# Products of a recommendation tower: one pass over 128 partitions, or two row tiles of 64

### Which function is being tuned?

```python
e = jnp.stack([tbl_f[ids[:, f]] for f in range(26)], axis=1)      # (1024, 26, 32)
x1 = jnp.einsum('bik,bjk,hij->bhk', e, e, W1) + b1[None, :, None]
x2 = jnp.einsum('bik,bjk,hij->bhk', x1, e, W2) + b2[None, :, None]
z = jnp.sum(jnp.concatenate([x1, x2], axis=1), axis=-1)           # (1024, 256)
h = jnp.concatenate([z, dense_ctx], axis=1)
h = jnp.maximum(h @ W_top1 + b_top1, 0.0)
h = jnp.maximum(h @ W_top2 + b_top2, 0.0)
return h @ W_top3
```

### What does the change do?

Each slot's matmul over 128 partitions becomes two, one over partitions 0 to 63 and one over 64 to 127. Each of them has a block-diagonal operand for its own two groups (54 columns instead of 108) and writes a bank of its own. A fill covers eight slots and two banks instead of four slots and one bank, and the ring holds two such pairs of banks. The copy out of PSUM takes both banks at once, 864 elements in place of 432; its innermost dimension is now the 27 fields, which lie 512 bytes apart in `prod`, where before it was four adjacent columns. `bd` is filled by ScalarE alone: for each of the two places within a row tile one copy over all 128 partitions, scaled by a column of ones and zeros (`group_is`), so that the zeros are written along with the values.

```diff
+ROW_TILES = 2
+BY_TILE = NG // ROW_TILES
+TILE_ROWS = P // ROW_TILES
...
-PER = 4
+PER = 8
 FILLS = NS // PER
 NFILL = 2 * FILLS
 RING = 4
+BUFFERS = RING // ROW_TILES
+FILLED = PER * BY_TILE * NJ
...
-        bd = [sb(f"bd{i}", [P, NS, NJ, NG]) for i in range(2)]
+        bd = [sb(f"bd{i}", [P, NS, BY_TILE, NJ]) for i in range(2)]
...
-        ring = [psum(f"ring{i}") for i in range(RING)]
+        ring = ctx.enter_context(nc.psum_tensor("ring", [P, RING, 512], F32))
...
-                first = isinstance(t, int) and t == 0
-                if x == 1 and not first:
-
-                    for g in range(BD_BY_SCALAR, NG):
-                        last = nc.vector.tensor_copy(bd_part(par, 1, g), own_fields(1)[K * g:K * g + K])
-                    last.then_inc(bd_by_vector, 1)
-
...
-            def fill_block_diagonal(x, t, par, g0=0, g1=NG):
+            def fill_block_diagonal(x, t, par):
 
                 act.wait_ge(xe_ready[x], t + 1)
-                for g in range(g0, g1):
-                    last = copy(bd_part(par, x, g), xe_part(x, g))
+                for i in range(BY_TILE):
+                    last = nc.scalar.mul(bd[par][:, :, i, FIRST_SLOT[x]:FIRST_SLOT[x] + SETS[x]], xe_fields(x),
+                                         group_is[:, i:i + 1])
                 if x == 1:
                     last.then_inc(bd_ready, 1)
...
-                    x = m // FILLS
+                    x, q, b = m // FILLS, m % FILLS, m % BUFFERS * ROW_TILES
                     act.wait_ge(fills, fills_before(t) + (m + 1))
-                    bank = tile_bank(t, m)[:, 0:PER * NJ * NG].rearrange("r (u j g) -> r u j g", g=NG, j=NJ)
-                    columns = slice(m % FILLS * PER, m % FILLS * PER + PER)
-                    copy(prod[0:ROWS[x], x, :, :].rearrange("r j (s g) -> r s j g", g=NG)[:, columns],
-                         bank[0:ROWS[x]]).then_inc(emptied_s, 1)
+                    columns = slice(q * PER * BY_TILE, (q + 1) * PER * BY_TILE)
+                    copy(prod[0:ROWS[x], x, :, :].rearrange("r j (h c) -> r h c j", h=ROW_TILES)[:, :, columns],
+                         ring[0:ROWS[x], b:b + ROW_TILES, 0:FILLED].rearrange("r h (c j) -> r h c j", j=NJ)
+                         ).then_inc(emptied_s, 1)
...
-                        pe.wait_ge(emptied_s, emptied_s_at(t, m - RING))
+                        pe.wait_ge(emptied_s, emptied_s_at(t, m - BUFFERS))
                     for u in range(PER):
-                        s = m % FILLS * PER + u
-                        mm = pe.matmul(tile_bank(t, m)[0:ROWS[x], u * NJ * NG:(u + 1) * NJ * NG],
-                                       pairs[:, s, ROW0[x]:ROW0[x] + ROWS[x]],
-                                       bd[par][:, s].rearrange("p j g -> p (j g)"), start=True, stop=True)
+                        s, c = m % FILLS * PER + u, u * BY_TILE * NJ
+                        for h in range(ROW_TILES):
+                            k = slice(TILE_ROWS * h, TILE_ROWS * h + TILE_ROWS)
+                            mm = pe.matmul(ring[0:ROWS[x], m % BUFFERS * ROW_TILES + h, c:c + BY_TILE * NJ],
+                                           pairs[k, s, ROW0[x]:ROW0[x] + ROWS[x]],
+                                           bd[par][k, s].rearrange("p i j -> p (i j)"), start=True, stop=True)
                     mm.then_inc(fills, 1)
```

More of the change, by code:

```diff
@@ L158 @@
 RING = 4
+BUFFERS = RING // ROW_TILES
+FILLED = PER * BY_TILE * NJ
+assert FILLED <= 512
 VT_OF_W1 = block_runs((VT_ONE[0], NVT))
@@ L192, in vt_run @@
     return VT_LATER[n - ADDED_FILL0] if ADDED_FILL0 <= n < TILE1 else None
-BD_BY_SCALAR = 2
 def fills_before(t):
@@ L243, in dlrm_kernel @@
         b2k = sb("b2k", [P, 1])
-        zero = sb("zero", [P, 1])
+        group_is = sb("group_is", [P, BY_TILE])
         row_ids = sb("row_ids", [P, CHUNKS], I32)
@@ L284, in dlrm_kernel @@
         ident_ready = sem("ident_ready")
-        cleared_vec = sem("cleared_vec")
-        ones_set = sem("ones_set")
+        groups_cleared, groups_set = sem("groups_cleared"), sem("groups_set")
         ids_ready = [sem(f"ids_ready{i}") for i in range(2)]
@@ L297, in dlrm_kernel @@
         picked = sem("picked")
-        zero_ready, bd_cleared = sem("zero_ready"), sem("bd_cleared")
         w1_folded = sem("w1_folded")
@@ L309, in dlrm_kernel @@
         bd_ready = sem("bd_ready")
-        bd_by_vector = sem("bd_by_vector")
         b2_scaled = sem("b2_scaled")
@@ L332, in ring_of @@
         def ring_of(n):
-            return ring[n % RING]
-        def tile_bank(t, m):
-            return ring_of((PRE if isinstance(t, int) and t == 0 else TILE1) + m)
+            return ring[:, n % RING, :]
         def weight_part(n):
@@ L349, in dlrm_kernel, with xe_fields @@
         last_h2_ps = (h2_ps, h1_ps)
[L351 to L357, removed]
+        def xe_fields(x):
+            return xe[:, :, XE0[x]:XE0[x] + SETS[x]]
         def own_fields(x):
@@ L462, in copy_ids @@
                 nc.vector.tensor_copy(ids_now[par][:], ids_sb[:, bass.ds(t, 1), :]).then_inc(ids_ready[par], 1)
-            nc.vector.memset(zero[:], 0.0).then_inc(zero_ready, 1)
             nc.vector.memset(pairs[:, :, ONE:ONE + 1], 1.0)
-            nc.vector.memset(bd[0][:], 0.0).then_inc(cleared_vec, 1)
+            nc.vector.memset(group_is[:], 0.0)
+            for par in range(2):
+                last = nc.vector.memset(bd[par][:, :, :, ONE_SLOT:ONE_SLOT + 1], 0.0)
+            last.then_inc(groups_cleared, 1)
             nc.vector.memset(w1s[:, ONE_A:AW], 0.0)
@@ L471, in _ @@
                 copy_ids(t, t)
[L473 to L479, removed]
+            dve.wait_ge(groups_cleared, 1)
+            for g in range(NG):
+                k, i = slice(K * g, K * g + K), g % BY_TILE
+                nc.vector.memset(group_is[k, i:i + 1], 1.0)
+                for par in range(2):
+                    last = nc.vector.memset(bd[par][k, :, i, ONE_SLOT:ONE_SLOT + 1], 1.0)
+            last.then_inc(groups_set, 1)
             def split_tables():
@@ L531, in _ @@
                                   ).then_inc(w1_spare, 1)
-            dve.wait_ge(bd_cleared, 1)
-            set_ones(1)
             dve.wait_ge(rows_counted, 1)
@@ L772, in last_mlp @@
                     act.wait_ge(last_h1_done, c + 1)
-                    nc.scalar.activation(h1_sb[:, c, :], ring[c][:, 0:P], ACT.Relu,
+                    nc.scalar.activation(h1_sb[:, c, :], ring[:, c, 0:P], ACT.Relu,
                                          bias=bt1_sb[:, c:c + 1]).then_inc(last_h1_out, 1)
@@ L809, in tile @@
                 if not last:
-                    fill_block_diagonal(1, t + 1, 1 - par, 0, BD_BY_SCALAR)
+                    fill_block_diagonal(1, t + 1, 1 - par)
                 empty_z(t)
@@ L817, in _ @@
             act.dma_start(columns_sb[:], columns).then_inc(mlp_in, 16)
-            act.wait_ge(zero_ready, 1)
-            copy(bd[1][:].rearrange("p s j g -> p (s j g)"), zero[:].broadcast_to([P, NS * NJ * NG])).then_inc(bd_cleared, 1)
             for j in range(NF):
@@ L829, in _ @@
             nc.scalar.mul(b2k[:], b2_sb[:], float(K)).then_inc(b2_scaled, 1)
-            act.wait_ge(ones_set, 2 * NG)
+            act.wait_ge(groups_set, 1)
             fill_block_diagonal(0, 0, 0)
@@ L843, in early_slot @@
             def early_slot(n):
-                if n >= RING:
+                if ADDED_FILL0 <= n < ADDED_FILL0 + RING:
+                    pe.wait_ge(emptied_s, ADDED_FILL0)
+                elif n >= RING:
                     pe.wait_ge(emptied_s, n - RING + 1)
@@ L855, in products @@
                         pe.wait_ge(bd_ready, t + 1)
-                        if not (isinstance(t, int) and t == 0):
-                            pe.wait_ge(bd_by_vector, t)
                     if isinstance(t, int) and t == 0:
-                        early_slot(PRE + m)
+                        pe.wait_ge(emptied_s, PRE + max(m + 1 - BUFFERS, 0))
                     else:
-                        pe.wait_ge(emptied_s, emptied_s_at(t, m - RING))
+                        pe.wait_ge(emptied_s, emptied_s_at(t, m - BUFFERS))
                     for u in range(PER):
-                        s = m % FILLS * PER + u
-                        mm = pe.matmul(tile_bank(t, m)[0:ROWS[x], u * NJ * NG:(u + 1) * NJ * NG],
-                                       pairs[:, s, ROW0[x]:ROW0[x] + ROWS[x]],
-                                       bd[par][:, s].rearrange("p j g -> p (j g)"), start=True, stop=True)
+                        s, c = m % FILLS * PER + u, u * BY_TILE * NJ
[4 more added lines that the diff above has]
+                                           bd[par][k, s].rearrange("p i j -> p (i j)"), start=True, stop=True)
                     mm.then_inc(fills, 1)
@@ L945, in last_mlp @@
                 for c in range(C1):
-                    layer1_of_dense(ring[c][:, 0:P], c, NT - 1, start=True)
+                    layer1_of_dense(ring[:, c, 0:P], c, NT - 1, start=True)
```

(8 more changed lines are left out.)

### Where does the old version spend its time?

How to read it: one execution, slowest core, us unless ns; L and a number is a source line. 1 busy time by engine, 2 the same in 40 slices (tenths; PEclk the granted TensorE clock), 3 DMA queues, 4 the chain that set the end, 5 groups by cost and what they waited for, 6 DMA issues and landing times. The chain is left out here.

```text
span 263.3 us, 6079 instructions
## 1 busy us (share of the span) xinstructions
PE 234.1 (89%) x2277; PEld 220.1 (84%) x2277; DVE 172.3 (65%) x392; ACT 157.5 (60%) x293; POOL 169.6 (64%) x175
## 2 busy tenths in 40 slices
PE   0799608977999999998999999989999999999986
PEld 0456308976999899998999899979998999899985
DVE  7976989999890789078906991599259915950000
ACT  5366873739657465747674766476647664766313
POOL 2787777787777777777777777777777777100000
PEclk9999965999999999999999999999999999999999
DMA  7942100213312330233123312321332123002200
GB/s 255 358 170 59 15 12 14 48 36 61 67 24 59 71 67 15 68 68 71 12 68 66 68 14 67 66 67 15 68 65 63 18 67 62 18 2 54 55 8 1
DMA packets 16337, 16.21 MB, mean 62 GB/s; under 512 B 5577, under 2 KB 13801, under 8 KB 16194
## 3 DMA queue, kind: packets, MB, share of 16 engines
q1 hardware_dynamic: 9746, 11.82, 16.1%
q0 software_dynamic: 5376, 2.76, 8.0%
q10 hardware_dynamic: 1200, 1.43, 1.6%
HBM read 10.03 MB, written 0.00 MB: 38 GB/s over the span
## 5 line engine op out<-in xcount | busy, mean ns | idle before, releaser
L445 POOL DMA_INDIRECT emb<-in_tbl,ids_now x168 | 168.8, 1005 | 54.9 <-issue 50.9
L865 PE MATMUL ring<-bd,pairs 128*91 128x108 f32 (+1 forms) x1024 | 100.1, 260 | 13.3 <-issue 10.0
L865 PEld LDWEIGHTS ring<-bd,pairs 128*91 128x91 f32 (+1 forms) x1024 | 98.0, 168 | 14.9 <-issue 14.8
L722 ACT ACTIVATE prod<-ring 91x432 f32<-91x432 f32 (+1 forms) x128 | 67.4, 529 | 30.3 <-PE ring L865 29.8
L576 DVE TENSOR_TENSOR pairs<-own,xe 128x896 f32<-128x896 f32 (+1 forms) x64 | 54.1, 913 | 0.3
L722 ACT ACTIVATE bd<-xe 32x416 f32<-32x416 f32 x50 | 48.3, 966 | 9.5 <-DVE xe L554 7.9
L879 PE MATMUL z_ps<-prod,vt 128*128 128x128 f32 x416 | 49.7, 277 | 1.9 <-DMA extra_sb<-prod 1.1
L879 PEld LDWEIGHTS z_ps<-prod,vt 128*128 128x128 f32 x416 | 47.6, 192 | 3.8 <-issue 2.2
L509 DVE TENSOR_REDUCE emb<-h_ps 128x160 f32<-128x480 f32 x8 | 5.2, 656 | 51.1 <-PE h_ps L904 43.2
L501 DVE TENSOR_SCALAR chosen<-ids_across,row_of 125x640 bf16<-125x640 int32 x64 | 31.7, 566 | 0.0
L1027 PE MATMUL ring<-w1s,w2t 128*128 128x365 f32 x52 | 19.8, 539 | 8.9 <-DVE w1s L530 8.4
(11 more groups left out here) (68 smaller groups left out, 158.3 us busy)
## 6 DMA issues: line engine op xcount, KB each, us to landing
emb<-in_tbl,ids_now POOLq DMA_INDIRECT x168
ids_across<-in_picked_ids SPq DMA_DIRECT2D x8, 320.0 KB, 3.7
extra_sb<-prod SPq DMA_DIRECT2D x24, 78.0 KB
prod<-prod SPq DMA_DIRECT2D x8, 175.5 KB
w2t<-in_L_rec_W SPq DMA_DIRECT2D x1, 1216.0 KB, 10.5
cross_sb<-prod SPq DMA_DIRECT2D x72, 6.5 KB
prod<-prod SPq DMA_DIRECT2D x8, 143.0 KB
wt_sb<-in_W_top SPq DMA_DIRECT2D x2, 512.0 KB, 12.6
```

The lines of the kernel that those rows point to most:

```text
L445: pool.indirect_dma_start(out=emb[par][:, K * f:K * f + K], out_offset=None, in_=tables[f][:, :], in_offset=bass.IndirectOffsetOnAxis(ap=i ...
L722: return nc.scalar.activation(dst, src, ACT.Copy)
L865: mm = pe.matmul(tile_bank(t, m)[0:ROWS[x], u * NJ * NG:(u + 1) * NJ * NG], pairs[:, s, ROW0[x]:ROW0[x] + ROWS[x]], bd[par][:, s].rearrang ...
```

### How fast was the old version?

| | |
|---|---|
| median of 3 runs | 266.04 us (265.53 to 268.8) |
| the profiled execution's own time | 265.31 us |
| its span in the trace | 263.3 us |
| TensorE matmul busy (PE) | 234.1 us, 89% |
| TensorE weight load busy (PEld) | 220.1 us, 84% |
| VectorE busy (DVE) | 172.3 us, 65% |
| ScalarE busy (ACT) | 157.5 us, 60% |
| GpSimd busy (POOL) | 169.6 us, 64% |
| granted TensorE clock, mean | 0.981 |

### What was predicted before the run?

The prediction took TensorE to set the time, its products staying near 12.3 us a tile: 266 us, plus 15 of waits for slower copies, minus 3 of waits for the masked copies, gives 278 us, range 260 to 340.

### Did it help?

The edit cost 5.2% of the run time.

The changed kernel took 280.66 us (median; 280.35 to 281.46) against 266.54 us of the kernel before on the same chip: 1.0522 times as long, with a 95% interval of 1.0449 to 1.0595. Some executions of a kernel run some per cent longer at a lower granted clock; the times and ratios here leave them out, and the one profile taken of such an execution, in the experiment that keeps TensorE at work, is read for its first tile alone.

The account below looks back on a forecast made before the run.

Parts of the forecast that it names:

- TensorE's products would stay near 12.3 us a tile: Steady tile: weight loads side by side in two row tiles keep products near 12.3 us; likelier than doubling, two to one.
- a copy of 864 elements, written one float at a time, would take 1.85 us: ScalarE's copy out of PSUM: 864 single-float writes at the old block-diagonal copy's pace, 14.8 us a tile instead of 8.5.
- TensorE would wait for these copies 1.5 to 2 us a tile, 15 us in all: TensorE's products: eight slots take about 1.5 us, so with two pairs of banks TensorE waits, about 15 us over eight tiles.
- the masked copies would save about 3 us of waits for the block-diagonal buffer: Filling `bd`: four copies near 0.6 us a tile instead of eight; only TensorE's waits go, about 3 us in all.
- the sum itself: Whole kernel: 266 + 15 (waits for copies) - 3 (waits for masked copies) = 278 us.
- the copy term: TensorE's waits for the slower copies out of PSUM: about 15 us over eight tiles.
- The rival in which everything overlaps and the time falls to 220 us: Products: loads and matmuls overlap, strided copy keeps old pace, six us a tile go; faster by over 2% had 0.17.

### Why was the prediction right, and which terms of its sum were not?

The forecast was 278 us, slower by 12; measured were 280.66 us, slower by 14 us (1.0522 of the kernel before). The main cause is the copy out of PSUM with its new order of writing: with the same copies writing contiguously, and nothing else changed, the kernel took 269.1 us, 11.6 us less. The rest is the first tile at half clock, which the forecast didn't have: with products over the whole array in the first tile alone the kernel took 276.7 us, 4 us less.

- That TensorE's products would stay near 12.3 us a tile, as each half-height matmul still loads 105 or 91 weight columns and the loads of the two row tiles run side by side: right. Where no bank was waited for they took 6.13 + 5.38 = 11.5 us. With 72 weight columns instead of 105 or 91 the same matmuls came every 35.3 ns instead of 47.9 or 42.0, and the loads of the two row tiles started 6 to 8 ns apart. Half the streamed columns in twice the matmuls thus gained under 0.8 us a tile. In the kernel before the loads did not show in the pace: a matmul came every 93 ns with 105 weight columns and with 91 alike. The split made the loads the limit, at nearly the same pace.
- That a copy of 864 elements, written one float at a time, would take 1.85 us: measured 1.67 us; written contiguously, 0.89 us. The pace that the forecast names, 966 ns for 416 elements, gives 2.0 us for 864; its 1.85 us has no working.
- That TensorE would wait for these copies 1.5 to 2 us a tile, 15 us in all: the mechanism was right, the size a little too high. Contiguous copies shortened a steady tile by 1.6 us (27.65 to 26.04) and the time by 11.6 us. Nearly all of the shorter tile lies in the products: from the start of each of their two groups to the start of what follows, they took 12.80 us in one tile, and with contiguous copies 11.38 us. The rows mark only 0.31 and 0.47 us of this as waits for a bank, because the records of neighbouring matmuls overlap (about 250 ns long, starting under 50 ns apart on average) and idle time counts only from the end of the last. The waits for DMAs fell by under 0.2 us a tile. That contiguous copies are also quicker than the old ones was not separated.
- That the masked copies would save about 3 us of waits for the block-diagonal buffer: about right. These waits came to 3.4 us in the steady tiles before, and there are none after. With contiguous copies a steady tile took 26.04 us against 26.64 before, 3.6 us over six tiles, in which the products have a part too.
- The step that failed is the sum itself, which took the first tile for a tile like the others. Its products took 21.4 us instead of 14.4, all of them at a granted clock of 0.50, while the kernel before was back at 1.0 after about 5 us of them. This put the second tile 7.2 us later (5.3 us later with contiguous copies). With products over all 128 partitions in the first tile alone the clock came back at the same point as before, at about 45 us. That the forecast came within 3 us of the measured time is in part luck: the copy term, too high by 3.4 us, made up for part of this missing one.
- The rival in which everything overlaps and the time falls to 220 us needed pairs of matmuls at 50 ns and copies at the old pace. Neither came: a pair cost 84 to 96 ns by its loads.

With contiguous copies and whole-array products in the first tile together the kernel took 1.0027 (0.9992 to 1.0063) of the time before: these two account for the loss within the interval. With these edits the contraction no longer finds the products where it takes them from, and the first tile sums over two groups, so no run shows what a kernel that keeps the reference's sums could win back. Why the slow products don't bring the clock back isn't settled: with TensorE kept at work until 1.5 us before them the clock fell to half about 2 us into them, and only 2.7 us were saved; in the steady tiles the same products run at full clock; and no run mixed other work into them.

### What carries over to other kernels?

Before splitting a matmul into row tiles, see whether its weight load or its streaming sets the pace, and whether the other lies close behind: halving rows and streamed columns leaves the load of each half as long as before, and two loads side by side only make up for having twice as many. Work out a copy's cost by what its innermost dimension writes: going from runs of four floats to single floats made it 1.6 times as slow per element, and the engine whose banks it frees pays. Look at the first tile by itself, as a stretch that recovers from an idle time need not behave like the steady ones.

### What did the runs show of the hardware?

TensorE, busy without a gap, stayed at half clock (0.50, 1.2 GHz) through 21 us of row-tiled products that loaded 105 and 91 weight columns, and left it only in the whole-array work behind them. In the same place whole-array products of 108 columns were back at 1.0 (2.4 GHz) after about 4 to 6 us, in the kernel before and in the two runs with such products in the first tile. Row tiles did not keep it down in every case: with 72 weight columns, in a single execution, the clock rose within these products, about 8 us after their start. Nor did they bring it down in the steady tiles, where some 6 us of them at a time ran at full clock.

TensorE's busy time and granted clock by stretch, with 72 weight columns; the products began at 38.88 us and ended at 51.3 us.

```profile
40.00:45.00 5.00, 5.00 (x88) 0.50 0.07 13
45.00:50.00 5.00, 5.00 (x127) 0.81 0.19 42
50.00:55.00 5.00, 3.37 (x81) 1.00 0.23 59
```
